# An attention and expert kernel: the prologue in another order, and the expert stage with transposed hidden rows and copied weights

## The edit

In the prologue VectorE rotates tile 0 before it makes its constants and rotates tiles 1 and 2 one after the other, with the four additions of the value bias behind them; TensorE projects in the same order, with the last tile's queries and keys after the first maxima. GpSimd's second fill of KA waits for the ordered biases; its fourth fill and its constants (the cleared padding rows among them) move into quad 2, and the write of the spare rows into quad 6. Three maxima of the first quad go ahead of its scores.

In the expert stage VectorE copies the block's w1 and w3 (128x352 each) to a fixed place, a block ahead. TensorE multiplies pieces of these, as the stationary side, by the transposed rows, so that up and gate come out transposed, in three pieces of 128 columns, and their product goes into the down product without a transpose. All loops over blocks are written out, and there are 39 blocks instead of 40. The diff, cut to its core:

```diff
-NBLK = T * TOPK // P + E
+NBLK = (T * TOPK + E * (P - 1)) // P
...
-        f_in, f_dst, f_xT, f_silu, f_h = after(PLACES, W), after(2 * PLACES, 4), after(2, P), after(2, F), after(2, F)
+        f_in, f_dst, f_xT, f_silu = after(PLACES, W), after(2 * PLACES, 4), after(2, P), after(2, FC * P)
         f_hT, f_out = after(2, FC, P), after(PLACES, D)
-        f_up, f_gate = [st[:, s, 0:F] for s in (0, 1)], [st[:, s, 0:F] for s in (2, 3)]
-        f_xT_bank, f_hT_bank, f_out_bank = maxbank[0][:, 0:P], maxbank[1][:, 0:2 * P], [acc[:, 0:D], side[:, 0:D]]
-        F_LAST = F - (FC - 1) * P
-        f_tail_bank = maxbank[0][0:F_LAST, P:2 * P]
-        assert FC == 3
+        f_w = late_use[:, 0:4 * F].rearrange("p (s j f) -> p s j f", s=2, j=2)
+        f_up, f_gate = [st[:, s, 0:FC * P] for s in (0, 1)], [st[:, s, 0:FC * P] for s in (2, 3)]
+        f_xT_bank, f_out_bank = maxbank[0][:, 0:P], [acc[:, 0:D], side[:, 0:D]]
...
+            pool.wait_ge(b_ordered, 1)
...
             subtract_second(1)
-            set_keys(3)
-            pool.wait_ge(keys_set, TILES)
-            constants()
             split(0)
...
+                if t == CONSTANTS_AT:
+                    constants()
+                    set_keys(3)
...
+                if t == LAST_TILE_AT + 2:
+                    act.wait_ge(pool_const, 2)
+                    act.dma_start(xs_dram[E * CAP:XS_ROWS, :].rearrange("(e p) w -> p e w", p=P), padrow[:, E:2 * E, :]).then_inc(spares_written, 16)
...
+            copy_rows_T(0)
+            for j in range(NBLK):
+                act.wait_ge(f_up_ready, j + 1)
+                if j >= 2:
+                    act.wait_ge(f_h_done, j - 1)
+                nc.scalar.activation(f_silu[:, j % 2, :], f_up[j % 2], ACT.Silu).then_inc(f_silu_done, 1)
+                if j + 1 < NBLK:
+                    copy_rows_T(j + 1)
+                if j:
+                    copy_out(j - 1)
+            copy_out(NBLK - 1)
...
+            rotate(0)
             constants()
-            for i in range(TILES - 1):
+            for i in range(1, TILES - 1):
                 rotate(i)
+            for i in range(TILES):
                 add_v_bias(i)
             for k in range(AHEAD):
                 reduce_max(k)
             last_max(0)
             V.memset(acc[:], 0.0).then_inc(dve_const, 1)
             rotate(TILES - 1)
-            add_v_bias(TILES - 1)
...
+            def copy_weights(j):
+                e = dve.value_load(blk_tab[0:1, 0, j:j + 1], min_val=0, max_val=E - 1)
+                if j >= 2:
+                    dve.wait_ge(f_gate_ready, j - 1)
+                for k, w in enumerate((w1, w3)):
+                    V.tensor_copy(f_w[:, j % 2, k, :], w[:, bass.ds(e, 1), :].rearrange("p e f -> p (e f)")).then_inc(f_w_copied, 1)
+
+            dve.wait_ge(expert_w_loaded, 16 * 4 * E)
+            dve.wait_ge(tab_done, 1)
+            copy_weights(0)
+            for j in range(NBLK):
+                if j + 1 < NBLK:
+                    copy_weights(j + 1)
+                dve.wait_ge(f_silu_done, j + 1)
+                dve.wait_ge(f_gate_ready, j + 1)
+                if j >= 2:
                     dve.wait_ge(f_out_ready, j - 1)
-                V.tensor_copy(f_hT[:, s % 2, 0:FC - 1, :], f_hT_bank.rearrange("p (c q) -> p c q", c=FC - 1)).then_inc(f_hT_copied, 1)
-
-            def expert_blocks(it, first=False):
-                for s in range(UNROLL):
-                    j = UNROLL * it + s
-                    if not first or s:
-                        copy_hT(j - 1, s - 1, not first or s >= 3)
-                    dve.wait_ge(f_silu_done, j + 1)
-                    dve.wait_ge(f_gate_ready, j + 1)
-                    if not first or s >= 2:
-                        dve.wait_ge(f_hT_ready, j - 1)
-                    V.tensor_tensor(f_h[:, s % 2, :], f_silu[:, s % 2, :], f_gate[s % 2], ALU.mult).then_inc(f_h_done, 1)
-
-            expert_blocks(0, first=True)
-            with dve.Fori(1, NBLK // UNROLL) as it:
-                expert_blocks(it)
-            copy_hT(NBLK - 1, UNROLL - 1, True)
+                V.tensor_tensor(f_hT[:, j % 2].rearrange("p c q -> p (c q)"), f_silu[:, j % 2, :], f_gate[j % 2], ALU.mult).then_inc(f_h_done, 1)
...
-            project_v(0)
-            for i in range(1, TILES - 1):
-                project_qk(i)
+            transpose_x(2)
+            project_qk(1)
+            transpose_x(3)
+            project_qk(2)
+            pe.wait_ge(w_qk_copied, 5)
+            pe.wait_ge(wT_copied, 3)
+            pe.wait_ge(xT_copied, TILES)
+            for i in range(TILES):
                 project_v(i)
-                transpose_x(i + 1)
-            project_qk(TILES - 1)
             pe.wait_ge(dve_const, 5)
-            pe.wait_ge(xT_copied, TILES)
             for k in range(AHEAD):
                 max_task(k)
-            pe.wait_ge(v_read, TILES - 1)
+            project_qk(TILES - 1)
+            pe.wait_ge(v_read, TILES)
             job("shift", 0)
-            pe.wait_ge(side_read, 1)
-            project_v(TILES - 1)
-            pe.wait_ge(v_read, TILES)
             pe.wait_ge(qk_read, 4 * TILES)
             pe.wait_ge(dve_const, 6)
             for t in range(QUADS + TAIL):
 
                 ahead = list(range(tasks_done(t - 1), tasks_done(t))) if t < QUADS else []
+                if t == 0:
+                    for k in ahead[0:3]:
+                        max_task(k)
+                    ahead = ahead[3:]
...
+            def hidden_T(j, k, dst, ready):
+                for c in range(FC):
+                    n = min(P, F - c * P)
+                    last = M.matmul(dst[0:n, c * P:(c + 1) * P], f_w[:, j % 2, k, c * P:c * P + n], f_xT[:, j % 2, :], start=True, stop=True)
+                last.then_inc(ready, 1)
+
...
+            rows_T(0)
+            for j in range(NBLK):
+                pe.wait_ge(f_xT_copied, j + 1)
+                pe.wait_ge(f_w_copied, 2 * j + 1)
+                if j >= 2:
+                    pe.wait_ge(f_silu_done, j - 1)
+                hidden_T(j, 0, f_up[j % 2], f_up_ready)
+                if j + 1 < NBLK:
+                    rows_T(j + 1)
+                pe.wait_ge(f_w_copied, 2 * j + 2)
+                if j >= 2:
+                    pe.wait_ge(f_h_done, j - 1)
+                hidden_T(j, 1, f_gate[j % 2], f_gate_ready)
+                if j:
+                    down(j - 1)
+            down(NBLK - 1)
...
```

More of the change, by code:

```diff
@@ L82 @@
 PLACES = 4
-UNROLL = 8
-PER_PASS = UNROLL // PLACES
 def quads_of(n):
@@ L154 @@
 KEYS_AT = {3: 2, 8: 3}
+CONSTANTS_AT = 2
 LAST_TILE_AT = 4
@@ L196, in side_jobs @@
         if MAX_QUAD[n] >= 0:
-            put(MAX_QUAD[n] + 2, "shift", n)
+            put(MAX_QUAD[n] + (1 if n == 1 else 2), "shift", n)
             assert MAX_QUAD[n] + 2 < FIRST_QUAD[n]
@@ L379, in build @@
         f_dst_kept, f_xT_ready, f_xT_copied, f_up_ready, f_gate_ready, f_silu_done, f_h_done = (sem(s) for s in ("f_dst_kept", "f_xT_ready", "f_xT_copied", "f_up_ready", "f_gate_ready", "f_silu_done", "f_h_done"))
-        f_hT_ready, f_hT_copied, f_tail_copied, f_out_ready, f_out_copied = (sem(s) for s in ("f_hT_ready", "f_hT_copied", "f_tail_copied", "f_out_ready", "f_out_copied"))
+        f_w_copied, f_out_ready, f_out_copied = sem("f_w_copied"), sem("f_out_ready"), sem("f_out_copied")
         y_loaded = [sem(f"y_loaded{i}") for i in range(TILES)]
@@ L496, in _ @@
             sp.wait_ge(scattered, 16 * BLOCKS * TOPK)
-            def load_rows(it, first=False):
-                for s in range(UNROLL):
-                    j = UNROLL * it + s
[L501 to L510, removed]
+            for j in range(NBLK):
+                row = sp.value_load(blk_tab[0:1, 1, j:j + 1], min_val=0, max_val=XS_ROWS - P)
+                if j >= PLACES:
+                    sp.wait_ge(f_xT_ready, j - PLACES + 1)
+                    sp.wait_ge(f_dst_kept, j - PLACES + 1)
+                sp.dma_start(f_in[:, j % PLACES, :], xs_dram[bass.ds(row, P), :]).then_inc(f_loaded[j % PLACES], 16)
             for s in range(PLACES):
-                sp.wait_ge(f_stored[s], 16 * NBLK // PLACES)
+                sp.wait_ge(f_stored[s], 16 * len(range(s, NBLK, PLACES)))
             yv = yt_dram[0:T * TOPK, :].rearrange("(i b p k) d -> i p b (k d)", b=BPT, p=P, k=TOPK)
@@ L713, in _ @@
             nc.scalar.activation(gw[:], acc[:, 2 * D:2 * D + E], ACT.Copy).then_inc(wT_copied, 1)
+            copy_xT(2)
             round_second(0, 0)
@@ L718, in _ @@
             round_second(0, 1)
-            copy_xT(2)
             act.wait_ge(rounded, 4)
@@ L739, in _ @@
             shift(0)
-            act.wait_ge(pool_const, 2)
-            act.dma_start(xs_dram[E * CAP:XS_ROWS, :].rearrange("(e p) w -> p e w", p=P), padrow[:, E:2 * E, :]).then_inc(spares_written, 16)
             for t in range(QUADS + TAIL):
@@ L789, in _, with copy_rows_T @@
             nc.scalar.activation(act_scratch[:], minus_half[:, 0:1], ACT.Silu)
-            def copy_xT(j, s):
```

(116 more changed lines are left out.)

## What the kernel has to compute

```python
q = rope(heads(x @ W_q.T + b_q)); k = rope(heads(x @ W_k.T + b_k)); v = heads(x @ W_v.T + b_v)
probs = softmax((q @ k.T + causal_mask) / sqrt(8))
x = layernorm(x + (probs @ v) @ W_o.T + b_o)
scores = softmax(x @ gate_w.T)
_, sel = top_k(scores + expert_bias, 2)          # 4096 pairs of token and expert
for e in range(8):                               # xe: its tokens, times their score
    out_e = (silu(xe @ w1[e]) * (xe @ w3[e])) @ w2[e]
x = layernorm(x + sum of each token's two out_e)
```

## Baseline

| what | value |
|---|---|
| time, median of 3 runs | 699.69 us (698.02 to 699.92) |
| the profiled execution, its span | 699.23 us, 697.3 us |
| busy: TensorE, VectorE, ScalarE, GpSimd | 592.5, 472.5, 387.2, 162.6 us |
| 600 to 620 us (expert stage), busy of 20 us: TensorE, VectorE, ScalarE, GpSimd | 18.21, 6.70, 8.47, 8.64 us |
| 40 to 50 us (end of the prologue), busy of 10 us: TensorE, VectorE, GpSimd | 3.33, 8.05, 6.75 us |
| granted TensorE clock, 600 to 620 us and 40 to 50 us | 1.00 and 0.56 of full speed |

### Its profile

The page is one execution under the profiler, slowest core; times in us unless marked ns, Lnnn a source line. Parts: engine busy times, 40 slices in busy tenths (PEclk is TensorE's granted clock), DMA queues, the critical chain, the costliest instruction groups (busy, mean ns, idle before and its releaser), DMA issues.

```text
span 697.3 us, 12107 instructions
## 1 busy us (share of the span) xinstructions
PE 592.5 (85%) x3977; PEld 269.3 (39%) x3978; DVE 472.5 (68%) x1057; ACT 387.2 (56%) x895; POOL 162.6 (23%) x252
## 2 busy tenths in 40 slices
PE   4857799999999899999999989999994089899940
PEld 2433344434344343433343433333322056666630
DVE  7677699889988889989888798896003423333315
ACT  1314557565677566666776666677991234444323
POOL 4662410100520100700000007000000424444435
PEclk9969999999999999999999999999997579999985
DMA  5431222011021010201000000000000211111123
GB/s 159 146 112 36 87 80 69 5 50 49 15 67 49 2 49 0 62 22 49 1 20 1 2 1 29 6 1 1 1 1 1 63 47 51 47 54 46 47 90 111
DMA packets 35379, 30.14 MB, mean 43 GB/s; under 512 B 4402, under 2 KB 33148, under 8 KB 35324
## 3 DMA queue, kind: packets, MB, share of 16 engines
q1 hardware_dynamic: 30480, 22.92, 11.5%
q0 software_dynamic: 2304, 4.79, 2.0%
q10 hardware_dynamic: 2540, 1.72, 0.8%
HBM read 12.87 MB, written 6.91 MB: 28 GB/s over the span
## 4 chain that ended last, share of the span: by engine, by line
PE 65%; DVE 15%; issue 10%; POOL 4%; DMA 3%; ACT 2%; SPq 1%; ACTq 0%; POOLq 0%; DVEq 0%
PE bank L1230 15%; PE scoresT L1215 13%; PE bank L1154 10%; DVE mpart L907 8%; PE scoresT L1154 5%; PE bank L1304 5%; PE scoresT L1318 4%; PE scoresT L1325 4%; PE scoresT L1217 1%; PE bank L1294 1%; PE bank L1156 1%; POOL KA L539 1%; POOL routed_rows L610 1%; DVE stats L921 1%; DMA QA<-mT 1%
## 5 line engine op out<-in xcount | busy, mean ns | idle before, releaser
L750 ACT ACTIVATE probs<-scoresT 128x512 f32<-128x512 f32 (+3 forms) x640 | 297.8, 541 | 135.9 <-PE scoresT L1215 67.2
L907 DVE TENSOR_REDUCE mpart<-bank 128x1 f32<-128x512 f32 (+3 forms) x432 | 248.0, 603 | 39.8 <-PE bank L1156 23.2
L1215 PE MATMUL scoresT<-QA,KA 110*128 110x512 bf16 (+3 forms) x640 | 215.1, 351 | 4.7 <-DMA QA<-mT 4.0
L1154 PE MATMUL bank<-KA,QA 107*128 107x512 bf16 (+3 forms) x432 | 150.9, 353 | 12.3 <-DVE mpart L907 7.8
L1230 PE MATMUL bank<-probs,vaug 128*9 128x512 f32 (+3 forms) x1280 | 147.3, 532 | 0.1
L907 DVE TENSOR_REDUCE mpart<-scoresT 128x1 f32<-128x512 f32 (+1 forms) x208 | 125.6, 604 | 16.6 <-PE scoresT L1156 10.1
L1215 PEld LDWEIGHTS scoresT<-QA,KA 110*128 110x128 bf16 x640 | 61.9, 98 | 97.9 <-ACT probs L750 58.1
L1154 PE MATMUL scoresT<-KA,QA 107*128 107x512 bf16 (+1 forms) x208 | 73.3, 353 | 5.2 <-DVE mpart L907 4.8
L1154 PEld LDWEIGHTS bank<-KA,QA 107*128 107x128 bf16 x432 | 42.2, 98 | 77.5 <-DVE mpart L907 55.3
L588 POOL CAST msplit<-negm 128x16 bf16<-128x16 f32 x16 | 3.1, 197 | 261.5 <-DVE negm L914 261.5
L1217 PE MATMUL scoresT<-mask_kq,identb 128*128 128x128 bf16 x256 | 55.6, 222 | 0.0
(11 more groups left out here) (157 smaller groups left out, 559.0 us busy)
## 6 DMA issues: line engine op xcount, KB each, us to landing
KA<-late_use SPq DMA_DIRECT2D x27, 128.0 KB
QA<-pro SPq DMA_DIRECT2D x108, 32.0 KB
pro<-in_L_ffn_w SPq DMA_DIRECT2D x16, 176.0 KB, 2.4
probs<-routed_rows SPq DMA_DIRECT2D x40, 66.0 KB, 1.9
pro<-const_cos_sin SPq DMA_DIRECT2D x8, 256.0 KB
pro<-expert_rows SPq DMA_DIRECT2D x4, 512.0 KB, 5.5
QA<-pro SPq DMA_DIRECT2D x18, 64.0 KB
xres<-in_L_attn_x SPq DMA_DIRECT2D x4, 256.0 KB, 7.8
```

The source lines that it names most:

```text
L750: nc.scalar.activation(probs[:, t % 2, hh, q0:QT], st[:, st_bank(m), q0:QT], ACT.Exp, scale=SCALE).then_inc(exp_done, 1)
L907: V.tensor_reduce(mpart[:, n % 4, c, bb * G + hh:bb * G + hh + 1], max_bank(k)[:, 0:w], X, ALU.max).then_inc(max_read, 1)
L1154: last = M.matmul(dst[:, 0:w], QA[0:SPAN, h, bb * P:(bb + 1) * P], KA[0:SPAN, h, c * QT:c * QT + w], start=True, stop=True)
L1215: last = M.matmul(dst[:, q0:QT], KA[0:ROWS, h, bass.ts(kb, P)], QA[0:ROWS, h, q0:QT], start=True, stop=True)
```

## Expected

The prediction took TensorE to set the pace of the expert stage. From 699.7 us it took 15 us for that stage and 2 us for the prologue, giving 683 us, range 674 to 693.

## Measured

Run time went down by 4.0%.

The changed kernel takes 671.98 us (median of 4 runs, 670.08 to 673.01) against 699.45 us before: a ratio of 0.9603, 95% interval 0.9583 to 0.9622, or 27.5 us less. The profiled execution took 672.58 us, its span is 670.7 us.

What follows compares the result with a forecast made beforehand.

Steps and rivals of the forecast that it cites:

- the price of the new block: Expert stage: one transpose, twelve up and gate passes and the down product take 2.3 to 2.7 us a block, 2.4 taken.
- the forecast's own sum for the stage: Expert stage: 40 blocks at 2.72 us become 39 at 2.4, 15 us less, between 4 and 19.
- The down product: Expert stage: its six passes were kept at 0.86 us a block, a mean that may hold a register wait.
- A pass of 128 columns: Expert stage, TensorE: each costs between 0.11 us, a transpose, and 0.14 us, the down product's mean.
- the gaps after every eight blocks: Expert stage: issue gaps, counted in 2.72 us a block against 2.48 of TensorE pieces, vanish with written-out loops.
- VectorE's copies stay hidden: Expert stage: two weight copies and a register load a block stay hidden, VectorE being busy a third of the stage.
- The rival: Expert stage: freshly copied weights or VectorE make a block exceed 3.0 us; at 3.3, kernel 718 us; chance slower 0.06.
- The 2 us counted for the prologue: Prologue: net gain of 2 us, from up to 3.5 us less against perhaps 1 to 2 us added.
- the clearing of the padding: Prologue, GpSimd: moved behind the first quads; with the spare rows' write moved from the shift, up to 3.5 us less.
- the cost of the four value projections in a row: Prologue, before the first maxima: each waits for VectorE to empty their one bank, perhaps 1 to 2 us lost.

## Looking back

### Why the forecast had the sign right and the gain too small

**The main cause of the 27.5 us** is TensorE's time for the expert blocks. Counted from the last routed row to the end, 140.0 us became 113.5 in the profiled executions, and kernels that take single steps of the change split the 26.5 us: writing out the loops 3.3, not waiting for a register load in front of a product 4.2, the transposed form of a block 16.7 (132.5 us in the old form without gaps, 115.8 in the new form, both with 40 blocks), one block fewer 2.3. The prologue has no part in this: with the old one put back the stretch takes 113.4 us.

**The step that failed is the price of the new block.** The forecast put it at 2.4 us, between 2.3 and 2.7; it measured 2.11 us. Over 39 blocks that is 11 us. With 2.11 in its place the forecast's own sum for the stage gives 40 x 2.72 - 39 x 2.11 = 26.5 us, which is what the trace shows. That it fits so closely is partly luck: 2.72 us a block counts five gaps where 40 blocks have four, 1.9 us too much, and the sum leaves out about as much that the change saves in the first and last blocks. Two terms of the 2.4 us were too large, by 0.29 us together:

- The down product was carried over at its 0.86 us, although the forecast itself noted that this might hold a wait for the register with its address. Six passes are 0.67 us: so long they took, with the same register, in the changed kernel and in the old form when the product was issued one product later. The other 0.19 us were a wait, and not for the register: the last down product of every eight blocks, which has no register load between the gate product and itself, took 0.86 us too. It was for VectorE's copy of the transposed hidden rows, 0.16 us behind whose end the weight loads begin (601.72 and 601.88 us in the kernel with its loops written out). The new form has no such copy, since up and gate come out transposed.
- A pass of 128 columns was put between 0.11 and 0.14 us, with the upper bound taken from that same 0.86; the 2.4 us hold 0.119 for it. It costs 0.111 us (19 passes in 2.11), which makes the other 0.10 us. The old wide product gave the number without a bound: 352 columns took 0.59 / 2 = 0.295 us a pass, and 128/352 of that is 0.107.

So the change trades three transposes (0.33 us) and a wait (0.19) for 0.15 us more of products (12 passes at 0.111 for 1.18 us): 0.37 us a block, 15 of the 16.7 us over 40 blocks. The rest lies in the first and the last blocks. In the first ones TensorE reaches its higher clock sooner (granted from 563 to 565 us: 0.50 of full speed before, 0.82 in the changed kernel), and the last one no longer goes through transposes and their copies.

**That the gaps after every eight blocks go was right, the reason was half of it.** They were put down to the hardware loop. With only the loops written out the kernel took 696.48 us and kept a gap of 0.84 to 0.94 us every eight blocks plus 0.26 us of a slower product behind it. They went only when the expert's number was also loaded into its register a product earlier (693.16 us). The changed kernel loses both at once, because the products at the start of a block read weights at a fixed place and need no register.

**That VectorE's copies stay hidden was right.** Two copies take 0.59 us and the gated product 0.55 us of a block's 2.11. The rival was that passes with copied weights, or VectorE, would make a block 3.0 us or more. With a piece of the down product left out a block took 1.88 us, so no other engine set the pace at 2.11, not GpSimd either, through which the chain of waits runs in the changed kernel.

**The 2 us counted for the prologue were neither found nor excluded.** With the old prologue put back the kernel took 672.61 us, against 671.98; the medians differ by 0.6 us, the ratios to before by 0.0029 or 2.0 us, and the intervals overlap. In the profiled executions nothing is left of the gain where the routing ends (557.2 us in both). Its parts came as foreseen: the clearing of the padding left the chain, the first shift landed after 2.09 us instead of 3.62. What was mis-sized is the cost of the four value projections in a row, put at 1 to 2 us. TensorE ran out of work at 24.5 us while VectorE finished its rotations, one of whose additions was held up by some 2.7 us; the granted clock fell to half, and each projection took 2.09 us plus VectorE's 0.70, then the moved query and key projections 5.20 us; the first scores came 3.3 us later than before. The scores then ran at full clock at once (1.00 from 53 to 60 us, where the kernel before had 0.50 from 50 to 53 and 0.87 from 53 to 60), and by 72 us the changed kernel was 1.9 us ahead, 1.4 at 396 us. In the profiled execution that lead went at 407 us, where the clock fell behind a 1.44 us wait that both kernels have. Of three profiled kernels with the new prologue two had this fall and one had not. The end of the routing varied by 4 us among kernels with the same old prologue, more than the lead in question, so the worth of the new order stays open.

### What to carry to other kernels

Price a new stream of products by the columns it sends through TensorE, from a product in the trace that waits for nothing, and not by the time of a group in the chain of waits, which can hold a wait that the change removes as well. A transpose on TensorE costs its own pass and, on top of that, a copy that other products must cover; here three passes were 0.33 us a block and the uncovered part of a copy 0.19. Computing a product in the orientation in which the next one wants it takes both away, and the added passes cost only 0.15 us here. Load a register that a product needs well ahead of it, above all where one loop body ends and the next begins: at four such places the late loads cost 4.2 us here.

### What the runs showed that was not expected

A full TensorE row does not say that TensorE is done waiting. The stretches from 600 to 620 us of the old form without gaps and of the changed kernel (columns: length, then busy time and count for PE, PEld, DVE, ACT and POOL, the granted clock, DMA share and GB/s):

```profile
600.00:620.00 20.00, 20.00 (x116) 13.90 (x115) 7.69 (x17) 9.21 (x32) 9.36 (x16) 1.00 0.20 55
```

```profile
600.00:620.00 20.00, 20.00 (x183) 20.00 (x182) 10.99 (x29) 9.05 (x30) 11.77 (x19) 1.00 0.23 64
```

Both have 20.00 us of matmuls, at 2.48 and 2.11 us a block, as the recorded matmuls overlap. The weight loads tell them apart: 13.90 us against 20.00. Not all of that difference is waiting, as four of the old form's fourteen loads in a block serve 352 columns each and the others 128. The Trainium skill, page "Perfetto Trace Analysis", section "Identifying the Most-Contended Engine", says that the matmul row's busy share is not a good measure of how near TensorE is to its limit and names that of the weight loads among what to use instead; these two rows agree.

In the changed prologue one of VectorE's additions of two 128x512 pieces took 3.41 us where its neighbours took 0.69 to 0.71, while GpSimd ran three operations on SBUF one after the other:

```profile
25.14 1.15 POOL L561 TENSOR_TENSOR pro<-pro,late_use 128x512 f32<-128x512 f32 x1
...
25.65 3.41 DVE L868 TENSOR_TENSOR pro<-pro 128x512 f32<-128x512 f32 x1
26.25 1.15 POOL L566 TENSOR_TENSOR pro<-pro 128x512 bf16<-128x512 f32 x1
...
27.36 1.15 POOL L566 TENSOR_TENSOR late_use<-pro,late_use 128x512 bf16<-128x512 f32 x1
```

GpSimd's third operation ended at 28.51 us and the addition at 29.06, 0.55 us later, a little less than an undisturbed addition takes. It held back the first addition of the value bias, and with it TensorE, for some 2.7 us. The Trainium skill, page "SBUF — State Buffer", section "SBUF: two separate sides", says that VectorE and GpSimd share a pair of ports that one of them holds for a whole instruction, and that a VectorE operation with two SBUF inputs meets it when GpSimd reads SBUF; the row fits that. It also suggests, though no run tests it, that GpSimd's next operations went ahead of the waiting one.
